# Cross attention and ternary feed-forward on eight cores: the maxima written from PSUM in every group, casts with two operations, another order of the loads

**Profiler page.** How to read it: one execution, slowest core, us unless ns; L and a number is a source line. 1 busy time by engine, 2 the same in 40 slices (tenths; PEclk the granted TensorE clock), 3 DMA queues, 4 the chain that set the end, 5 groups by cost and what they waited for, 6 DMA issues and landing times.

```text
span 148.1 us, 2115 instructions; the slowest of 8 cores (141.0 to 148.1 us)
## 1 busy us (share of the span) xinstructions
PE 117.8 (80%) x707; PEld 55.2 (37%) x707; DVE 103.3 (70%) x216; ACT 86.9 (59%) x122; POOL 82.1 (55%) x91
## 2 busy tenths in 40 slices
PE   6878999899867791899900999987998954989991
PEld 2446666565422340334300334433433412424440
DVE  2777997998747981548810468999599919789802
ACT  3744455369705992676900278998655982677440
POOL 4056255999559910699999950000299982039700
PEclk9999999999977999559985579999999998799999
DMA  3899888999999999992098007521200000000011
GB/s 77 261 331 289 265 197 188 244 234 248 205 195 239 289 189 257 198 150 58 7 280 321 6 33 230 175 71 40 71 4 0 2 0 0 0 0 0 0 71 71
DMA packets 12978, 20.35 MB, mean 137 GB/s; under 512 B 1520, under 2 KB 9840, under 8 KB 12584
## 3 DMA queue, kind: packets, MB, share of 16 engines
q1 hardware_dynamic: 12968, 20.23, 54.4%
HBM read 13.90 MB, written 1.31 MB: 103 GB/s over the span
## 4 chain that ended last, share of the span: by engine, by line
DMA 22%; PE 20%; SPq 17%; POOL 16%; DVE 11%; ACT 6%; issue 5%; ACTq 0%; POOLq 0%; DVEq 0%
DMA q_t<-w_raw 12%; SPq L266 7%; POOL w_raw L1163 6%; DMA q_t<-neg_rows 6%; SPq L273 6%; PE ps_a L595 5%; DMA tern<-in_wk 4%; PE ps_b L566 4%; DVE w_raw L906 3%; PE ps_o L507 3%; PE ps_b L491 3%; SPq L317 2%; PE ps_a L453 2%; ACT weights L766 2%; POOL tern L1179 1%
## 5 line engine op out<-in xcount | busy, mean ns | idle before, releaser
L936 DVE TENSOR_REDUCE neg_max<-ps_a 128x1 f32<-128x512 f32 x64 | 41.8, 687 | 23.4 <-PE ps_a L453 23.4
L766 ACT ACTIVATE weights<-ps_b 128x1024 f32<-128x1024 f32 x32 | 32.3, 1023 | 20.2 <-PE ps_b L491 19.9
L1163 POOL TENSOR_SCALAR w_raw<-w_raw,w_scale 128x1024 f32<-128x1024 f32 x16 | 18.2, 1146 | 27.2 <-DVE w_scale L972 27.2
L453 PE MATMUL ps_a<-k_t,q_t 96*128 96x512 bf16 x64 | 25.7, 418 | 6.9 <-DMA q_t<-w_raw 4.8
L491 PE MATMUL ps_b<-q_t,k_t 104*128 104x256 bf16 x128 | 21.1, 291 | 8.9 <-DMA q_t<-neg_rows 8.8
L507 PE MATMUL ps_o<-weights,v 128*32 128x256 f32 x256 | 23.1, 438 | 0.4 <-ACT o_sb L758 0.4
L491 PEld LDWEIGHTS ps_b<-q_t,k_t 104*128 104x128 bf16 x128 | 12.4, 102 | 17.2 <-DMA q_t<-neg_rows 9.6
L453 PEld LDWEIGHTS ps_a<-k_t,q_t 96*128 96x128 bf16 x64 | 6.2, 100 | 21.8 <-DVE neg_max L936 11.9
L1173 POOL TENSOR_SCALAR tern<-w_raw 128x1024 bf16<-128x1024 f32 x10 | 10.4, 1043 | 1.0 <-POOL w_raw L1163 0.3
L1179 POOL TENSOR_SCALAR tern<-tern 128x1024 bf16<-128x1024 bf16 x10 | 10.5, 1049 | 0.8
L566 PE MATMUL ps_b<-tern,w_raw 128*128 128x512 bf16 x32 | 9.3, 442 | 1.0 <-ACT w_raw L771 1.0
(11 more groups left out here) (150 smaller groups left out, 190.4 us busy)
## 6 DMA issues: line engine op xcount, KB each, us to landing
w_raw<-in_w SPq DMA_DIRECT2D x8, 512.0 KB, 9.9
k_t<-w_raw SPq DMA_DIRECT2D x24, 128.0 KB, 6.5
w_raw<-in_w SPq DMA_DIRECT2D x2, 1536.0 KB, 13.6
q_t<-w_raw SPq DMA_DIRECT2D x24, 64.0 KB, 7.0
w_raw<-in_w SPq DMA_DIRECT2D x1, 1024.0 KB, 14.4
out_dram<-o_sb SPq DMA_DIRECT2D x6, 128.0 KB, 5.6
wout<-in_wout SPq DMA_DIRECT2D x1, 768.0 KB, 4.4
x_in<-in_x SPq DMA_DIRECT2D x1, 512.0 KB, 5.5
```

Of the source, the lines that this page charges most:

```text
L453: pe.matmul(ps_a[k % 2][:, :], q_t[0:ROWS, g % SLOTS, h, bass.ts(t, P)], k_t[0:ROWS, g % SLOTS, h, :], start=True, stop=True).then_inc(a_d ...
L766: act.activation(weights[:, kt, :], ps_b[kt % 2][:, :], ACT.Exp, scale=SCALE).then_inc(exp_done, 1)
L936: dve.tensor_reduce(neg_max[:, g, n, 0:1], ps_a[k % 2][:, :], AX.X, ALU.max, negate=True).then_inc(a_taken, 1)
L1163: pool.tensor_scalar(piece, piece, w_scale[:, m:m + 1], ROUND, ALU.mult, ALU.add).then_inc(w_rounded, 1)
```

**Old kernel.**

- time, median of 3 (lowest, highest): 150.76 us (150.12 to 151.35)
- the profiled execution's own time: 150.12 us
- its span, slowest core (all cores): 148.1 us (141.0 to 148.1)
- TensorE busy: 117.8 us (80%)
- VectorE busy: 103.3 us (70%)
- ScalarE busy: 86.9 us (59%)
- GpSimd busy: 82.1 us (55%)
- DMA traffic: 20.35 MB, mean 137 GB/s

**Computes.**

```python
def xattn(x, ctx, pos):                       # 32 heads of 16, 512 keys
    q = rope((x @ Wq).reshape(b, n, 32, 16), pos)
    k, v = split(ctx @ Wkv)                   # k = rope(k, pos)
    w = softmax(einsum("bqhd,bkhd->bhqk", q, k) / 4)
    return einsum("bhqk,bkhd->bqhd", w, v) @ Wout + bout

def ffn(x):                                   # hidden 2048
    h = bit_linear(rms_norm(x, gamma), w1)
    return bit_linear(gelu(h), w2)            # exact gelu

def bit_linear(x, w):
    s = 127 / max(max|x| over the row, 1e-5); xq = round(x * s) / s
    t = 1 / max(mean|w|, 1e-5);               wq = clip(round(w * t), -1, 1) / t
    return xq @ wq.T

x = x + xattn(layernorm(x), ctx, pos)         # x [4, 512, 512], ctx [4, 512, 256]
x = x + ffn(layernorm(x))
```

**Patch.** ScalarE writes the maxima to the four heads' rows in all groups, and the spreading DMA with its buffer and its waits goes. The moves of the third chunk (`move_part(2, ...)`) are issued with no weight load among them; the bias, the last piece of the first weights and the pieces of the second stand behind them, and the piece of 1.5 MB that stood ahead of the fourth chunk's moves stands behind these. ScalarE's sums of the weights are put at other slots of the loop. GpSimd's two casts to bf16 have a second multiplication by 1.0. The residual's product stands a little earlier, and the first output projection a little later.

```diff
-SUM1_SLOTS = (1, 3, 4, 6)
-SUM2_SLOTS = {10: 0, 14: 1, 18: 5, 21: 6, 23: 7}
+SUM1_SLOTS = {1: 4, 3: 6, 6: 7}
+SUM2_SLOTS = {10: 0, 14: 1, 18: 5, 22: 6, 26: 7}
...
@@ sync
                 load_w(0, 5)
                 move_part(1, 2)
                 copy_selectors(0)
+                load_w(0, 6)
+                for part in range(PARTS):
+                    move_part(2, part)
+                copy_selectors(1)
+                load_w(0, 7)
                 sp.dma_start(bias[:, :], A["bout"].partition_broadcast(P)).then_inc(const_landed, 16)
-                load_w(0, 6)
-                move_part(2, 0)
-                load_w(0, 7)
-                move_part(2, 1)
+                move_part(3, 0)
                 load_w(1, 0)
-                move_part(2, 2)
-                copy_selectors(1)
-                sp.wait_ge(low_done[3], 1)
+                move_part(3, 1)
+                move_part(3, 2)
                 load_w(1, 2)
-                for part in range(PARTS):
-                    move_part(3, part)
                 for c in (2, 3):
                     sp.wait_ge(qk_landed[c], CHUNK_MOVED)
                 load_w(1, 1)
...
-                    if g + 1 in neg_landed:
-                        spread_max(g + 1)
...
@@ tensor, logits_b
                     elif kt == 0:
-                        if g < SPREAD_FROM:
-                            pe.wait_ge(neg_copied, g + 1)
-                        else:
-                            pe.wait_ge(neg_landed[g], 16)
+                        pe.wait_ge(neg_copied, g + 1)
...
@@ tensor, the loop
-                        if g == GROUPS - 1 and kt == 0:
+                        if g == GROUPS - 2 and kt == 2:
                             add_residual(0)
                 values(GROUPS - 1, KT - 2)
-                project_out(0, 0)
                 values(GROUPS - 1, KT - 1)
                 move_sums(GROUPS - 2)
                 move_sums(GROUPS - 1)
+                project_out(0, 0)
                 project_out(0, 1)
...
@@ scalar, copy_max
                     rows = ps_t[ROWS:ROWS + MROWS, 0:QUERIES // 2].bitcast(BF16)
-                    if g < SPREAD_FROM:
-                        act.activation(q_t[ROWS:ROWS + MROWS, g, :, :], rows.unsqueeze(1).broadcast_to([MROWS, GH, QUERIES]), ACT.Copy).then_inc(neg_copied, 1)
-                    else:
-                        if g - 2 in neg_landed:
-                            act.wait_ge(neg_landed[g - 2], 16)
-                        act.activation(neg_rows[ROWS:ROWS + MROWS, g % 2, :], rows, ACT.Copy).then_inc(neg_copied, 1)
+                    act.activation(q_t[ROWS:ROWS + MROWS, g, :, :], rows.unsqueeze(1).broadcast_to([MROWS, GH, QUERIES]), ACT.Copy).then_inc(neg_copied, 1)
...
@@ scalar, the loop
                     if slot == 3:
+                        sum_piece(5)
                         copy_max(1)
...
                     if slot in SUM1_SLOTS:
-                        sum_piece(SUM_PIECES - len(SUM1_SLOTS) + SUM1_SLOTS.index(slot))
+                        sum_piece(SUM1_SLOTS[slot])
...
@@ gpsimd
-                    pool.tensor_scalar(parts[:, c % 2, 0, :], rot_of[c], 1.0, None, ALU.mult).then_inc(high_done, 1)
+                    pool.tensor_scalar(parts[:, c % 2, 0, :], rot_of[c], 1.0, 1.0, ALU.mult, ALU.mult).then_inc(high_done, 1)
...
-                    pool.tensor_scalar(parts[:, c % 2, 1, :], rot_of[c], 1.0, None, ALU.mult).then_inc(mid_done, 1)
+                    pool.tensor_scalar(parts[:, c % 2, 1, :], rot_of[c], 1.0, 1.0, ALU.mult, ALU.mult).then_inc(mid_done, 1)
```

More of the change, by code:

```diff
@@ L64 @@
 SIGNED = SUM_PIECES - POOL_SECOND
-SPREAD_FROM = 4
 START_FILLERS = 11
@@ L125, in build @@
         weights = sb("weights", [P, KT, GH * QUERIES])
-        neg_rows = sb("neg_rows", [P, 2, QUERIES], BF16)
         selector = sb("selector", [P, GH])
@@ L229, in build @@
         neg_high, neg_ready, neg_turned, neg_copied = sem("neg_high"), sem("neg_ready"), sem("neg_turned"), sem("neg_copied")
-        neg_landed = {g: sem(f"neg_landed{g}") for g in range(SPREAD_FROM, GROUPS)}
         b_done, exp_done, pv_done, o_copied = sem("b_done"), sem("exp_done"), sem("pv_done"), sem("o_copied")
@@ L307, in load_w @@
                     sp.dma_start(w_raw[:, m, first:end], A["w"][at:at + P * (end - first)].rearrange("(p k) -> p k", p=P)).then_inc(w_landed[m][c], 16)
[L309 to L313, removed]
                 def store_out(g):
```

**After the run.** The kernel now needs 6.4% less time.

The changed kernel takes 141.66 us (median of 12, 140.23 to 144.16) against 150.97 us of the kernel before (149.74 to 151.51): ratio 0.9357, 95% interval 0.9314 to 0.9399. That is 9.3 us less; 9.7 us had been forecast, for 140.8 us. Medians here are over all executions of a kernel, while ratios leave out those in which one die ran longer at a lower clock or which took over 1.5% more than the kernel's fastest; of the run with the spread alone a single execution is left, of 144.06 us, so it has no ratio.

A forecast was written before the change was run, and what follows sets the result against it. In attention, transfers were taken as the limit around the change, not the engines. Gains of 15.5 us less costs of 5.8 us gave 9.7 us less: 140.8 us, range 137.0 to 145.0.

The forecast's parts named there:

- The second wait: TensorE's wait to 81.74 us for group 4's maxima: goes altogether, 8.0 us, plus about 2 us of slow clock behind it.
- The copy of group 3's output: ScalarE's copy waits for the first store, still behind the last chunk and a 1.5 MB load: costs about 3 us.
- The first stop: TensorE's wait to 58.84 us for the third chunk's queries and keys: shrinks, 3.0 us and about 2.5 us of clock.
- the late last piece of the weights: Last first-layer weight piece lands later in the attention loop; its sum holds ScalarE about 1.3 us.
- ScalarE's spreads: Writing maxima to the heads' rows takes ScalarE 1.02 instead of 0.38 us in four groups: 1.5 us net cost.
- GpSimd's casts: Casts of 2.14 us fall to near 1.04 us; nothing counted, as SyncE's queue was busy and DMA full until 66 us.
- The other side: Late pieces and late store stop ScalarE 8 us each, clock falls, gain is eaten: 153 us; slower given 0.02.
- the tail: GpSimd's rounding from the second weight scale at 106.34 to 120.54 us and what follows: unchanged, all changes lie ahead.
- The rival that the reordering is the main cause: Follow-ups' theory: SyncE sits on the last chunk until 70.7 us; spread alone gives 147 to 149 us; no chance given.

**Why the prediction was right, and which of its terms were mis-sized.**

The forecast was 140.8 us and 141.66 us were measured, from 150.97 (ratio 0.9357, 0.9314 to 0.9399). The forecast's own sum, 9.7 us less than 150.76, gives 141.1 us. The direction and the main cause were right; that the sum came so close is partly luck, as two errors in it cancel.

The main cause is the spread of the maxima by ScalarE. With that and the casts, and the old issue order, the kernel took 143.45 us beside 150.88 us of the kernel before on that chip: 7.4 of the 10.0 us that the whole change brought there (140.92 us). That the casts have no part in it is shown by the kernels that differ in them alone: their ratios to the kernel before lie 0.003 to 0.005 apart, in either direction, within their intervals. In the three pairs of kernels that differ in the spread alone and have a ratio, it is worth 3.6 to 4.5% of the time, 5 to 7 us. The kernel before had TensorE stand 5 to 8 us for group 4's maxima, since their transfer could be issued only when SyncE had seen the last chunk land, and then went behind a 1.5 MB load. Now ScalarE, which has the maxima in PSUM at that time anyway, writes them where they are wanted.

Point by point:

- *"The second wait goes altogether, 8.0 us, and some 2 us of slow clock."* Right for the wait: on no core of the changed kernel does TensorE wait for a spread. The granted clock was 0.50 at 81 to 87 us before, behind the stop, and is 1.00 at 76 to 80 us on core 5 now, though TensorE idled there for 1.1 us. It does not stay up everywhere: in another execution of the changed kernel it still fell behind this place in four of eight cores, and on these the loop took 20.1 us from the copy of group 3's output to that of group 6's, where it took 18.5 us on the others.
- *"The copy of group 3's output then waits for the first store, about 3 us."* Right. ScalarE waited 1.57 us on core 5, 0.7 to 3.5 us over the cores of another execution, and 0.3 to 5.3 us with the old order. A stop behind the late last chunk was not abolished, it was handed from the spread to the store, at about half the size or less. From the copy of group 2's output to that of group 3's, over this stop, the eight cores took 15.2 us on average before and 7.5 and 8.8 us in two executions now: 6.4 to 7.7 us won, where 8 + 2 - 3 = 7 had been forecast. The Trainium skill, in "DMA: Bandwidth & Descriptors", section "Queues, rings and completion order", says that descriptors are consumed in ring order on each DMA engine; the trace agrees, with a 128 KB store issued at 68.05 us, right behind a 1.5 MB load, that landed at about 77.1, 0.3 us after the load (76.8).
- *"The first stop shrinks, 3.0 us and about 2.5 us of clock; the late last piece of the weights costs 1.3 us."* This is the step that was mis-sized. TensorE's wait for the third chunk is gone, but ScalarE waits up to 4.3 us for the last 512 KB piece, which now stands behind that chunk, where I had put 1.3 us: on core 5 the piece landed at 56.5 us, where it had landed at 51.5 before. The stop changed its cause and stayed in its place: on that core TensorE idled 3.73 us before 57.95, and 3.56 us before 59.48 in the kernel before, and the clock was 0.50 over 58 to 63 us, as it had been 0.53. So the slow clock that I had counted as won was not. The copy of group 2's output, behind this stop, came 1.5 and 1.8 us sooner on average over the cores of two executions, where 4.2 us net (5.5 less 1.3) had been forecast for it. With ScalarE's spread in place the reordering as a whole brought 2.5 us (143.45 to 140.92); without it, beside the old spread and the old casts, the kernel took 0.975 of the time, 3.8 us of 151 less.
- With that last piece of the first weights issued ahead of the third chunk, its stop went and the clock was 1.00 over 58 to 63 us in seven of eight cores, but ScalarE then stood 2.2 to 4.3 us for the next piece, the first of the second weights, and the clock of five cores fell behind that. The time was 141.05 us, ratio 0.9308 (0.9251 to 0.9366). Whether that is a gain over the change isn't settled by these intervals.
- *"ScalarE's spreads cost 1.5 us net"*, and nothing was counted for the new slots of ScalarE's sums and the new place of the residual's product. This is the error on the other side. Three of the four spreads lie between the copy of group 3's output and that of group 6's. With the old slots and the clock at 1.00 this stretch took 19.7 us, in the kernel before as in the two cores of the kernel with ScalarE's spread, the short casts and the old order whose clock stayed up: the three spreads cost nothing that shows. In the changed kernel it took 18.5 us on ten of the eleven cores of two executions whose clock stayed up. So the loop won 1.2 us there, which no term of the forecast had. No run separates the slots and the residual's place from the issue order, but no transfer is waited for in this stretch of the changed kernel, and in the old slots two of the 1.24 us sums fall into group 5, in the new ones one into each of groups 4 to 6.
- *"Nothing is won by GpSimd's casts, as issues and transfers hide them."* Right. Alone they gave 149.6 us beside 150.42, ratio 0.9968 (0.9897 to 1.004), though each fell from 2.13 to 0.83 us; with the one-operation casts put back in the changed kernel it took 139.46 us, ratio 0.9307 (0.92 to 0.9413). The size of the cast itself was off, as I had put it at about 1.04 us.
- *"The other side: the late pieces and the late store stop ScalarE for 8 us each, 153 us."* Both stops came, each at about half that or less: up to 4.3 us for the piece and 3.5 us for the store.
- *"All of this lies ahead of the second weight scale, and the tail is unchanged."* Right. On one core the scale moved from 104.70 to 95.05 us and the span from 146.5 to 136.8.

The rival that the reordering is the main cause, and that the spread alone is worth little because the store becomes the new stop, has its mechanism right and its size wrong: with the old order the store's stop was 3.1 us on average over the cores where the spread's had been 6.6. What stays open is the exact split. From the kernel before, the reordering alone took 2.5% off, the spread with the casts 4.8%, and both 6.4%.

**What to carry to other kernels.**

When a small transfer sits in a loop's dependency chain, ask what its issuing queue waits for and what was issued ahead of it: here a 16 KB transfer cost 5 to 8 us, and 0.64 us more of an engine that had room replaced it. Before counting a stop as gone, find the next thing that shares its cause, since the store behind the same late landing took about 3 us back with the old order of issues. And when loads are reordered for one consumer, check the first use of each load that moved back: a 512 KB piece, sent behind the chunk it used to precede, stopped the same loop at the same place, and when it was sent ahead again, the next piece did.

**What the runs showed of the hardware.**

- GpSimd's cast of 128x768 from f32 to bf16 took 2.13 us with one operation (multiply by 1.0) and 0.83 us with two (multiply by 1.0 twice): 2.6 times faster with more arithmetic asked for. I had not expected the longer form to be that much shorter.
- On core 5 of the changed kernel, the granted clock of TensorE fell to its lower level (0.50, which is 1.2 GHz of 2.4) behind an idle time of 3.73 us and stayed at 1.00 behind one of 1.09 us. The Trainium skill, in "TensorE: Matmul & The Clock Gate", section "What's actually happening", has the same two levels and an idle engine falling to the lower one; the trace agrees.
- With the new issue order and the old spread, the spread was issued 5.4 us sooner on one core, and the wait for it was 7.06 us instead of 6.45, since the loop that wanted it had moved forward too; over the eight cores the wait fell only from 6.6 to 5.3 us on average.
- A 128 KB store issued 0.4 us behind a 1.5 MB load landed 9.1 us after its issue, 0.3 us behind the load.
